# Graph attention in pairs of heads: one adjacency product for two heads

### Which function is being tuned?

```python
# N = 2048, D_IN = 512, H = 16, DH = 32, ALPHA = 0.2, MASK_VAL = -65500.0
seq = (x @ W_seq).reshape(N, H, DH)
score1 = jnp.einsum('nhd,d->hn', seq, a1)
score2 = jnp.einsum('nhd,d->hn', seq, a2)
scores = score1[:, :, None] + score2[:, None, :]
scores = jax.nn.leaky_relu(scores, negative_slope=ALPHA)
scores = scores + (1.0 - adj)[None, :, :] * MASK_VAL
attn = jax.nn.softmax(scores, axis=-1)
hidden = jnp.einsum('hij,jhd->ihd', attn, seq).reshape(N, D_IN)
hidden = hidden @ W_out + b_out
return jax.nn.elu(hidden)
```

### Which lines change?

- The adjacency bits become 240.0 where they were 112.0, a byte that is -112 as fp8: the adjacency product comes out with its sign turned. The third, negated part of the tables goes.
- Tables of two heads lie side by side. In the even head, one adjacency matmul for each (j, n) has 132 columns, 66 for each of the two heads; in the odd head there is none. The mask matmuls stay at 132 columns in each head.
- The odd head's sums begin at PSUM column 3 * DC = 99. It shares 33 columns with the even head, and VectorE sets these to zero behind each half of the even head's `combine`.
- The tiles j come in groups of 4, 2, 2, 2, 2, 4 for each half, where they came in groups of 2.
- ScalarE's and VectorE's heads are written out, the copy `steep_now` goes, values and tables are made two heads ahead, and `value` and `seq` move in memory.

```diff
+LINK = 240.0
...
-        tables = [after(f"tables{k}", [P, T, 3 * VC], F16) for k in range(2)]
-        value = after("value", [P, T, VC], F32)
+        tables = [after(f"tables{k}", [P, T, 2, 2 * VC], F16) for k in range(2)]
...
             def evacuate_low(h):
                 wait(act, head_done, h)
                 for half in range(2):
-                    act.wait_ge(head_summed, h * 2 + half + 1)
+                    if h % 2 == 1 and half == 1:
+                        act.wait_ge(mask_used, (h + 1) * T)
+                    else:
+                        act.wait_ge(head_summed, h // 2 * 3 + h % 2 * 2 + half + 1)
                     s = slice(half * T // 2, (half + 1) * T // 2)
-                    act.activation(both[:, s, :], node_ps[:, s, VC:2 * VC], ACT.Copy, scale=1.0 / LO).then_inc(lo_ready, 1)
-
-            def head(h, k):
+                    first = h % 2 * 3 * DC
+                    act.activation(both[:, s, :], node_ps[:, s, first + VC:first + 2 * VC], ACT.Copy, scale=1.0 / LO).then_inc(lo_ready, 1)
+
+            def head(h):
+                k = h % 2
+                act.wait_ge(a_row_in[k], (h // 2 + 1) * 16)
                 for n, j in enumerate(ACT_TILES):
-                    if n == 0:
-                        act.wait_ge(a_row_in[k], (h // 2 + 1) * 16 if isinstance(h, int) else (h - k) * 8 + 16)
-                        act.wait_ge(value_ready, h + 1)
-
-                    wait_apart(act, mask_ready, (h if n >= NT else h - 1) * T + ACT_TILES[n - NT] + 1)
-                    act.activation(relus[n % NT][:], a_row[k][:], ACT.Relu, scale=STEEP, bias=steep_now[:, k, j:j + 1],
+                    wait(act, mask_ready, (h if n >= NT else h - 1) * T + ACT_TILES[n - NT] + 1)
+                    act.activation(relus[n % NT][:], a_row[k][:], ACT.Relu, scale=STEEP, bias=steep_b[:, h, j:j + 1],
                                    saturate=False).then_inc(relu_ready, 1)
-                    if n == 4 and live(h, 1, H):
+                    if n == 4 and h > 0:
                         evacuate_low(h - 1)
-            head(0, 0)
-            with act.Fori(0, (H - 2) // 2) as i:
-                head(i * 2 + 1, 1)
-                head(i * 2 + 2, 0)
-            head(H - 1, 1)
+            act.wait_ge(factors_ready, 1)
+            for h in range(H):
+                head(h)
...
-                    dve.tensor_scalar(adj_b[k][:], adj_b[k][:], lonely[:, k:k + 1], EDGE, ALU.add, ALU.mult).then_inc(adjb_ready, 1)
+                    dve.tensor_scalar(adj_b[k][:], adj_b[k][:], lonely[:, k:k + 1], LINK, ALU.add, ALU.mult).then_inc(adjb_ready, 1)
...
-            def values(h, k):
-                dve.tensor_scalar(steep_now[:, k, :], steep_b[:, bass.ds(h, 1), :].rearrange("p o t -> p (o t)"), 1.0, None, ALU.mult)
+            def values(h):
+                wait(dve, table_ready, h)
                 v = value[:].rearrange("p t (b c) -> p t b c", b=2)
-                u, uV = (a[:, bass.ds(h, 1), :, :].rearrange("p o t b -> p (o t) b") for a in (uu, uuV))
-                dve.tensor_tensor(v[:, :, :, 0:DH], seq[:, :, bass.ds(h * DH, DH)].unsqueeze(2).broadcast_to([P, T, 2, DH]),
+                u, uV = uu[:, h, :, :], uuV[:, h, :, :]
+                dve.tensor_tensor(v[:, :, :, 0:DH], seq[:, :, h * DH:(h + 1) * DH].unsqueeze(2).broadcast_to([P, T, 2, DH]),
                                   uV.unsqueeze(3).broadcast_to([P, T, 2, DH]), ALU.mult)
                 dve.tensor_copy(v[:, :, :, DH], u).then_inc(value_ready, 1)
 
-            def split(h, k):
+            def split(h):
                 dve.wait_ge(value_ready, h + 1)
-                tb = tables[k]
+                wait(dve, mask_used, (h - h % 2 - 2) * T)
+                tb = tables[h // 2 % 2][:, :, h % 2, :]
                 steps.done(dve.tensor_scalar(tb[:, :, 0:VC], value[:], 1.0 / LO, None, ALU.mult))
-                steps.done(dve.scalar_tensor_tensor(out=tb[:, :, VC:2 * VC], in0=tb[:, :, 0:VC], scalar=-LO, in1=value[:],
-                                                    op0=ALU.mult, op1=ALU.add))
-                dve.tensor_scalar(tb[:, :, 2 * VC:3 * VC].rearrange("p t (b c) -> p t b c", b=2),
-                                  tb[:, :, 0:2 * VC].rearrange("p t (b c) -> p t b c", b=2)[:, :, :, DC:VC],
-                                  -1.0, None, ALU.mult).then_inc(table_ready, 1)
+                dve.scalar_tensor_tensor(out=tb[:, :, VC:2 * VC], in0=tb[:, :, 0:VC], scalar=-LO, in1=value[:],
+                                         op0=ALU.mult, op1=ALU.add).then_inc(table_ready, 1)
+
+            def combine_half(h, half):
+                s = slice(half * T // 2, (half + 1) * T // 2)
+                first = h % 2 * 3 * DC
+                dve.wait_ge(lo_ready, h * 2 + half + 1)
+                ins = dve.tensor_tensor(both[:, s, :], node_ps[:, s, first:first + VC], both[:, s, :], ALU.add)
+                if h % 2 == 0:
+                    ins = dve.memset(node_ps[:, s, 3 * DC:4 * DC], 0.0)
+                ins.then_inc(sums_free, 1)
 
             def combine(h):
                 for half in range(2):
-                    s = slice(half * T // 2, (half + 1) * T // 2)
-                    dve.wait_ge(lo_ready, h * 2 + half + 1)
-                    ins = dve.tensor_tensor(both[:, s, :], node_ps[:, s, 0:VC], both[:, s, :], ALU.add).then_inc(sums_free, 1)
+                    combine_half(h, half)
 
             def weigh(h):
                 dve.wait_ge(sums_free, h * 2 + 4)
                 b4 = both[:].rearrange("p t (b c) -> p t b c", b=2)
-                A = ratio[:, bass.ds(h, 1), :].rearrange("p o t -> p (o t)").unsqueeze(2).broadcast_to([P, T, DC])
+                A = ratio[:, h, :].unsqueeze(2).broadcast_to([P, T, DC])
                 steps.done(dve.tensor_tensor(b4[:, :, 1, :], b4[:, :, 1, :], A, ALU.mult))
-                dve.tensor_tensor(hid[:, :, bass.ds(h, 1), :].rearrange("p t o c -> p t (o c)"), b4[:, :, 0, :], b4[:, :, 1, :],
-                                  ALU.add).then_inc(head_done, 1)
+                dve.tensor_tensor(hid[:, :, h, :], b4[:, :, 0, :], b4[:, :, 1, :], ALU.add).then_inc(head_done, 1)
 
             dve.sem_inc(sums_free, 2)
...
-                    if j == 5 and live(h, 1, H):
+                    if j == 5 and h > 0:
                         combine(h - 1)
-                    if j == 7 and live(h, 1, H):
+                    if j == 7 and h > 0:
                         weigh(h - 1)
                     if j == 0 or j - 1 in DVE_TILES and d < len(DVE_TILES):
                         compare(d)
-                    if not isinstance(h, int) or h + 1 < H:
-                        if j == 9:
-                            values(h + 1, 1 - k)
-                        if j == 12:
-                            split(h + 1, 1 - k)
-            head(0, 0)
-            per = 3
-            start = steps.base + steps.n
-            with dve.Fori(0, (H - 2) // 2) as i:
-                for k in range(2):
-                    steps.base, steps.n = start + i * (2 * per) + k * per, 0
-                    head(i * 2 + (1 + k), 1 - k)
-                    assert steps.n == per
...
+            def turns():
+                for a, n in ((0, 4), (4, 2), (6, 2), (8, 2), (10, 2), (12, 4)):
+                    for half in range(2):
+                        for j in range(a, a + n):
+                            yield half, j
+
             for h in range(H):
-                pe.wait_ge(table_ready, h + 1)
-                tb = tables[h % 2]
-
-
-                for half, j in ((b, a + c) for a in range(0, T, 2) for b in range(2) for c in range(2)):
+                if h % 2 == 0:
+                    pe.wait_ge(table_ready, h + 2)
+                tb = tables[h // 2 % 2]
+                first = h % 2 * 3 * DC
+                for half, j in turns():
                     if half == 0:
                         pe.wait_ge(mask_ready, h * T + j + 1)
                     if j == 0:
                         pe.wait_ge(sums_free, h * 2 + 1 + half)
                     for n in range(half * T // 2, (half + 1) * T // 2):
                         cols = slice(n * P, (n + 1) * P)
-                        ins = pe.matmul(node_ps[:, n, 0:2 * VC], masks[j % NM][:, cols].bitcast(F8), tb[:, j, 0:2 * VC],
-                                        start=(j == 0 and n % 2 == 0), stop=False, skip_group_check=True)
+                        ins = pe.matmul(node_ps[:, n, first:first + 2 * VC], masks[j % NM][:, cols].bitcast(F8), tb[:, j, h % 2, :],
+                                        start=(h % 2 == 0 and j == 0 and n % 2 == 0), stop=(h % 2 == 1 and j == T - 1), skip_group_check=True)
                         if n == T - 1:
                             ins.then_inc(mask_used, 1)
-                        ins = pe.matmul(node_ps[:, n, 0:2 * VC].rearrange("p (b c) -> p b c", b=2)[:, :, DC:VC],
-                                        adjT[:, j, cols].bitcast(F8), tb[:, j, 2 * VC:3 * VC].rearrange("p (b c) -> p b c", b=2),
```

(57 more changed lines are left out.)

### Where does the old version spend its time?

One profiled execution on the slowest core, in us unless ns is written; L12 is line 12 of the kernel. 1 busy time (PEld: TensorE's weight loads), 2 busy tenths in 40 slices (PEclk: granted clock), 3 DMA queues, 4 the chain that ended last, 5 costly groups with the idle time before them and its releaser, 6 DMA issues.

```text
span 1013.5 us, 27598 instructions
## 1 busy us (share of the span) xinstructions
PE 921.9 (91%) x11695; PEld 848.1 (84%) x11695; DVE 731.6 (72%) x1057; ACT 667.9 (66%) x610; POOL 45.1 (4%) x55
## 2 busy tenths in 40 slices
PE   1898599999999999999899950999999999999996
PEld 1898499999999999999856640989898998989895
DVE  6996698999999999999568873556474837455550
ACT  4796698999999999999335551647372736445360
POOL 3000000000000000000000025000000000000000
PEclk9999699999999999999999965899999999999998
DMA  7687211111111111120091154356656666656510
GB/s 261 244 292 243 89 44 44 44 45 44 44 45 44 60 70 44 44 96 4 25 371 52 52 218 144 125 166 229 195 201 197 219 201 209 210 189 222 175 55 14
DMA packets 54192, 133.47 MB, mean 132 GB/s; under 512 B 3890, under 2 KB 3890, under 8 KB 49984
## 3 DMA queue, kind: packets, MB, share of 16 engines
q1 hardware_dynamic: 51536, 124.25, 36.2%
q0 software_dynamic: 2560, 7.75, 1.9%
HBM read 115.69 MB, written 16.97 MB: 131 GB/s over the span
## 4 chain that ended last, share of the span: by engine, by line
PE 89%; DVE 4%; DMA 2%; issue 2%; POOL 2%; ACT 1%; SPq 0%; POOLq 0%; DVEq 0%; ACTq 0%
PE ps L928 41%; PE ps L986 23%; PE ps L990 13%; PE ps L1005 6%; PE ps L923 3%; POOL slots_dram L455 1%; PE ps L943 1%; PE ps L1011 1%; DVE w_times_a L322 1%; DMA router_sb<-in_L_ffn_router_w_dram 1%; DVE w_score L631 1%; DMA a_row<-s1T_dram 0%; PE ps L966 0%; DMA slot_rows<-slots_dram 0%; DVE mask L759 0%
## 5 line engine op out<-in xcount | busy, mean ns | idle before, releaser
L986 PE MATMUL ps<-tables,mask 128*128 128x132 f16 x4096 | 377.9, 222 | 14.8 <-DVE mask L759 11.0
L986 PEld LDWEIGHTS ps<-tables,mask 128*128 128x128 fp8e4 x4096 | 374.9, 99 | 17.3 <-issue 17.0
L990 PE MATMUL ps<-tables,adjT 128*128 128x66 f16 x4096 | 377.5, 197 | 0.0
L990 PEld LDWEIGHTS ps<-tables,adjT 128*128 128x128 fp8e4 x4096 | 374.0, 98 | 0.0
L520 ACT ACTIVATE relu<-a_row,steep_now 128x2048 fp8e4<-128x2048 f32 x176 | 334.8, 1990 | 4.9 <-DMA a_row<-s1T_dram 4.9
L876 DVE TENSOR_TENSOR w_lo<-w_raw,w_hi 128x2048 fp32r<-128x2048 f32 x64 | 144.5, 2289 | 36.9 <-ACT w_hi L569 36.9
L928 PE MATMUL ps<-xT_hi,w_hi 128*128 128x256 f32 x512 | 146.1, 285 | 1.4 <-DVE xT_lo L882 1.4
L576 ACT ACTIVATE h_raw<-ps 128x512 f32<-128x512 f32 x64 | 38.3, 599 | 165.3 <-PE ps L928 165.3
L928 PE MATMUL ps<-xT_hi,w_lo 128*128 128x256 f32 x512 | 146.4, 286 | 0.0
L928 PE MATMUL ps<-xT_lo,w_hi 128*128 128x256 f32 x512 | 145.4, 284 | 0.0
L759 DVE TENSOR_TENSOR mask<-relu,adjT 128x512 int32<-128x512 int32 x176 | 119.3, 685 | 5.0 <-ACT relu L520 4.1
(11 more groups left out here) (153 smaller groups left out, 1120.5 us busy)
## 6 DMA issues: line engine op xcount, KB each, us to landing
w_raw<-in_L_ffn_w_dram SPq DMA_DIRECT2D x64, 1024.0 KB, 5.4
adj_in<-in_adj_dram SPq DMA_DIRECT2D x16, 1024.0 KB, 5.2
a_row<-s1T_dram SPq DMA_DIRECT2D x16, 1024.0 KB, 4.7
slots_dram<-slot_init SPq DMA_DIRECT2D x1, 4128.0 KB, 17.1
slot_rows<-slots_dram SPq DMA_DIRECT2D x16, 258.0 KB, 2.9
x_in<-in_x_dram SPq DMA_DIRECT2D x16, 256.0 KB, 5.3
rows<-in_x_dram SPq DMA_DIRECT2D x4, 1024.0 KB, 8.7
out_dram<-rows SPq DMA_DIRECT2D x16, 256.0 KB, 2.0
```

What stands on the lines that cost most here:

```text
L986: ins = pe.matmul(node_ps[:, n, 0:2 * VC], masks[j % NM][:, cols].bitcast(F8), tb[:, j, 0:2 * VC], start=(j == 0 and n % 2 == 0), stop=Fal ...
L990: ins = pe.matmul(node_ps[:, n, 0:2 * VC].rearrange("p (b c) -> p b c", b=2)[:, :, DC:VC], adjT[:, j, cols].bitcast(F8), tb[:, j, 2 * VC:3 ...
```

### What were the times without the change?

| | us |
|---|---|
| median of 3 runs | 1015.13 |
| profiled execution | 1015.21 |
| its span | 1013.5 |
| TensorE busy (PE) | 921.9 (91%) |
| VectorE busy (DVE) | 731.6 (72%) |
| ScalarE busy (ACT) | 667.9 (66%) |
| matmuls with a mask, 4096 of 132 columns (L986) | 377.9 busy |
| matmuls with the adjacency, 4096 of 66 columns (L990) | 377.5 busy |
| comparisons on ScalarE, 176 (L520) | 334.8 busy |

### What did the forecast say?

TensorE was taken to bound the kernel before by a hair; seven pairs at 5.8 us more, a last odd head of about 18.5 us and a slower first head add 35 to 40 us, the clock about 10: 1061 us, range 1044 to 1078.

### Faster or slower?

Run time went up by 4.5%.

The changed kernel took 1061.66 us (median of 4 runs, 1060.79 to 1062.29) against 1016.12 us for the kernel before, measured beside it (4 runs): a ratio of 1.0447, with a 95% interval of 1.0432 to 1.0462. It is slower by 45.5 us. The profiled execution has a span of 1060.1 us.

The account below looks back on a forecast made before the run.

Parts of the forecast that it names:

- TensorE set the pace before, by a hair: Kernel before: a head takes 23.48 us, TensorE is busy for 23.39 of them, ScalarE and VectorE for 22.
- The pairing saves one matmul in four but no column, which is worth little: TensorE, pair of heads: 396 columns either way; a pair could come down from 46.9 to 44.7 us.
- The engines can't run that far ahead, so the odd head isn't hidden: Odd head: about 22.9 us between copies isn't hidden, so a pair takes 52.7 us, 5.8 more than before.
- ScalarE's comparisons are the chain, and VectorE's work lies beside it: Copy to copy: 11 comparisons, 20.92 us, plus copies and an addition; VectorE's removed table copy and loop overhead lie off the path.
- The idle stretch costs a slow clock, about 10 us in all: TensorE idles or waits some 8 us per odd head; a lower clock then costs about 2 us, seven times, partly hidden.
- The last odd head takes about 18.5 us: End of the kernel: the odd head after seven full pairs was put at about 18.5 us.
- The sum: Whole kernel: 35 to 40 us more from pairs and end heads, about 10 us from the clock, 1061 us predicted.
- The other side at 998 us, if the odd head were hidden: Masks and comparisons run further ahead, saving 2.2 us a pair, giving 998 us; chance of faster 0.04.

### Why was the prediction right, and where it was off?

The main cause of the loss is the pairing itself, by the uneven load that it gives TensorE. It moved the adjacency work of two heads into the even one, so that TensorE needs 30.4 us for an even head and 15.2 for an odd one, while ScalarE and VectorE still needed 21 to 23 us for each and could not run ahead to even it out. With the pairing alone undone, the kernel took 1011.29 us instead of 1061.66. With the pairing kept, but the odd head's sums taken out behind the second comparison and mask 1 of the next head and the tables of both heads made in the even head, it took 1003.25 us, against 1015.87 for the kernel before.

- **TensorE set the pace before, by a hair.** Right. It was busy for 23.39 of 23.48 us a head.
- **The pairing saves one matmul in four but no column, which is worth little.** Right in kind, too high in size. The prediction took 115 to 119 ns for the two matmuls of one neighbour tile and one output tile in an even head, for which it had no row (its own 0.46 ns a column makes 122), and so 29.8 us for an even head and 44.7 a pair in place of 46.9. Measured at the upper clock were 30.39 us for an even head and 15.2 for the last odd one, so 45.6 a pair. With the pairing alone undone TensorE was busy for only 45.97 us a pair, so the pairing itself takes about 0.4 us a pair off TensorE (45.55 in the kernel that took 1003.25 us), and the rest comes from other parts of the change. A matmul of 132 columns takes 30.39 / 512 = 59.4 ns. The Trainium skill (TensorE: Matmul & The Clock Gate, Wait — 56ns, not 53.3ns?) puts back-to-back warm matmuls at their columns over 2.4 GHz plus about 2.5 ns; for 132 columns that is an estimate of 57.5 ns by the page, and these traces show 1.9 ns more.
- **The engines can't run that far ahead, so the odd head isn't hidden.** Right, and the step that decided. The forecast was 22.9 us for an odd head. Measured were 22.77, of which TensorE worked 17.23, part of that at the lower clock, so it was idle for 5.5 us, where 8 were forecast. ScalarE came to the copies of the odd sums straight from 11 comparisons (20.92 us), and TensorE, done with the odd head, stood idle for 2.95 us until the addition. The Trainium skill (TensorE: Matmul & The Clock Gate, Architectural detail: the array is 16× 32×32, not 1× 128×128) calls the queues of ScalarE and VectorE strictly first in, first out; the trace agrees, as the sums were finished at 334.89 and the copy still ran behind all 11 comparisons, at 336.36.
- **ScalarE's comparisons are the chain, and VectorE's work lies beside it.** This step fell short. VectorE's queue in the odd head was just as long: its sixth mask was done at 336.80, and ScalarE's first copy at 336.97. With copies and additions moved earlier the kernel took 1031.77 us, and only when VectorE's tables (3.4 us a head) left the odd head as well did it come down to 1003.25. With ScalarE's copies moved and VectorE's additions left, it took 1086.83 us, more than the changed kernel, since the masks ahead of the addition then wait for comparisons behind the copies. So two queues held the odd head. VectorE's additions alone were not moved, so that they would not have been enough by themselves is argued and not shown.
- **The idle stretch costs a slow clock, about 10 us in all.** Right in size for the even heads, with a caveat. Each of the seven began at 0.50 of the clock (1.2 GHz), for about 3 us, and took 31.84 us; where small matmuls had filled the gap ahead of it, an even head took 30.46. Seven times 1.4 is 10 us. The slow stretch in the middle of the odd head costs nothing, as TensorE waits behind it in any case: with 64 small matmuls six pairs were without it and took 54.78 us each, no less than 54.61. The whole kernel gained only 6.05 us by the filling (1055.61 against 1061.66): two of its seven even heads still began at the lower level, behind a wait of only 0.89 us, and where the gap was fully closed the filling lengthened the odd head by 0.5 us.
- **The last odd head takes about 18.5 us.** Too long: 15.5 were measured. The term had masks coming at the pace of a full odd head, but the last one makes neither tables (3.4 us) nor comparisons for a next head.
- **The sum.** The forecast of 7 x 5.8 for the pairs and 10 for the clock gives 7.2 us a pair. Measured were 54.61 - 46.94 = 7.67. That term was low by 3 us in seven pairs, the last head was forecast 3 us too long, and the two errors cancel: 1061 forecast, 1061.66 measured. All else, the first head included, added 1 us between the two profiled executions, about as much as the forecast left for it. The agreement to the microsecond is luck; the mechanism isn't.
- **The other side at 998 us, if the odd head were hidden.** It didn't happen by itself. With the two queues re-timed the odd head is hidden and the kernel took 1003.25 us, but the price was too high: a pair took 46.15 us, 0.8 less than before and not 2.2. The rest of the gain lies at the ends: the last odd head took 15.2 us where the last head had taken 23.5. Nor is all of it due to the pairing, as without it a pair took 46.38 us. The queues were not re-timed with the pairing undone.

Of the rivals, written-out code, the zeroing of 33 columns, the order of the tiles and the early tables are ruled out as causes: all of them were in the kernel that took 1011.29 us. The wider adjacency matmul, 132 columns for two heads, isn't the cause either: the kernel that took 1003.25 us has it.

### What carries over to other kernels?

An even split is worth more than a small saving: before work is moved between two steps of a pipeline, take for each step the longest engine, not the average of the pair, and ask how far the others may run ahead. The limit isn't only the buffers (8 masks here) but where a copy or an addition that frees the next step stands in a queue that is served in order; shift it with the load. Buffers do count in the even heads: between 150 and 520 us VectorE waited 48.4 us, in 46 waits, for a mask buffer to come free. More than 8 were not tried. Move the copies and additions in all queues that depend on one another together: ScalarE's copies moved alone cost 25.2 us.

### What did the runs show of the hardware that had not been expected?

- In the changed kernel the granted clock fell to its lower level (1.2 GHz) twice in each of the seven pairs: behind a wait for masks of 2.3 us in the middle of the odd head, and behind one of 2.95 us at its end. It was back at the upper level after 3 to 4 us. But the same wait for masks was followed by a slow stretch in only one of seven pairs in the run with 64 small matmuls, and in four of seven with 144. In that last run two even heads began at 0.50 behind a wait of 0.89 us, after 3.7 us of small matmuls, and one behind the same wait did not. So such a gap may or may not bring the lower level; what decides isn't shown here.
- 144 matmuls of 24 columns took 3.75 us, 26 ns each, where 132 columns take 59.4. The Trainium skill (TensorE: Matmul & The Clock Gate, Wait — 56ns, not 53.3ns?) says that matmuls never start closer than about 25 ns, however small; this trace agrees. At 2.4 GHz, 24 columns would by themselves be 10 ns (an estimate).
